# One-hot tables in PSUM and a backward scatter without a bounds check in the flow stage of a graph network

### What does this kernel compute?

```python
past, future = edge_index                     # src, dst; 400000 each
x_p, x_f = x[past], x[future]                 # rows of 32
flow_fwd = concat([x_f, x_p, edge_attr], 1)   # edge_attr: 16 wide
flow_bwd = concat([x_p, x_f, edge_attr], 1)
h = relu(concat([flow_fwd, flow_bwd], 0) @ Wf1 + bf1) @ Wf2 + bf2   # 64 wide
flow_total = segment_sum(h, concat([future, past], 0), 12500)
x = layernorm(x + mlp(flow_total))
```

### What does the change do?

Two things in the function `flow`. The two tables that the one-hot comparisons read (block numbers, and the column numbers twice over) are copied once into a bank of PSUM, and both comparisons read them there. The four backward scatters lose their bounds check; a masked slot now gets a place of its own in 2 x 512 spare rows behind the backward rows, from a table `spare` that GpSimd writes once.

```diff
--- before.py
+++ after.py
@@ -123,7 +123,7 @@
         s_ea16 = nc.dram_tensor("edges_ea16", (E + CH, EA), FP32).ap()
         h_dram = nc.dram_tensor("h_rows", (NB * P, C), FP32).ap()
         qp_dram = nc.dram_tensor("qp_rows", (NB * P, 2 * H), FP32).ap()
-        bwd_dram = nc.dram_tensor("backward_rows", (E + CHS, BW), FP32).ap()
+        bwd_dram = nc.dram_tensor("backward_rows", (E + CHS + 2 * CH, BW), FP32).ap()
         NCT, NCS = table_chunks(CH), table_chunks(CHS)
         tab_i = [nc.dram_tensor(f"chunk_tables_i{k}", (r, n), I32).ap() for k, r, n in ((0, 4, NCT), (1, 2, NCS))]
         tab_f = [nc.dram_tensor(f"chunk_tables_f{k}", (1, n), FP32).ap() for k, n in ((0, NCT), (1, NCS))]
@@ -1244,6 +1244,8 @@
         pq_win = two("pq_win", [P, 2 * H])
         fwd = two("fwd", [P, T, FW])
         bwd = two("bwd", [P, T, BW])
+        cols_p = own.enter_context(nc.psum_tensor(f"{tag}_cols_p", [P, 512], FP32))
+        blocks_p, col2_p = cols_p[:, 0:NB], cols_p[:, P:3 * P]
         rank_p = own.enter_context(nc.psum_tensor(f"{tag}_rank_p", [P, 512], FP32))
         hot_p = own.enter_context(nc.psum_tensor(f"{tag}_hot_p", [P, 512], FP32))
         ea_p = own.enter_context(nc.psum_tensor(f"{tag}_ea_p", [P, 512], FP32))
@@ -1253,9 +1255,10 @@
          relu_done, fwd_done, added, idx_ready, sent, ranked, rank_read) = (sem2(n) for n in (
              "loaded", "gathered", "keys_read", "ea_turned", "hot_s_ready", "hot_ready", "hot_turned", "turned_out",
              "hid_done", "relu_done", "fwd_done", "added", "idx_ready", "sent", "ranked", "rank_read"))
-        vec, init = sem("vec"), sem("init")
+        vec, init, spare_ready = sem("vec"), sem("init"), sem("spare_ready")
+        spare = two("spare", [P, T])
         begin_row = own.enter_context(nc.sbuf_tensor(f"{tag}_begin_row", [1, T, NB], FP32))
-        INIT = 9
+        INIT = 11
         block = own.enter_context(nc.Block())
 
         @block.sync
@@ -1284,7 +1287,7 @@
                 for j in range(T):
                     pool.indirect_dma_start(
                         out=bwd_dram[:, :], out_offset=bass.IndirectOffsetOnAxis(ap=idx[u][:, j:j + 1].bitcast(U32), axis=0),
-                        in_=bwd[u][:, j, :], in_offset=None, bounds_check=E - 1, oob_is_err=False,
+                        in_=bwd[u][:, j, :], in_offset=None,
                     ).then_inc(sent[u], 16)
 
             def gather(i, u):
@@ -1299,6 +1302,9 @@
                     ).then_inc(gathered[u], 16)
                 if started(i) or u:
                     send(*before(i, u))
+            for u in range(2):
+                nc.gpsimd.iota(spare[u][:, :], [[P, T]], base=E + CHS + u * CH, channel_multiplier=1,
+                               allow_small_or_imprecise_dtypes=True).then_inc(spare_ready, 1)
             n = turns_of(pool, loops, 0, 2)
             turns(pool, n, gather, send)
             for u in range(2):
@@ -1314,6 +1320,9 @@
                 nc.vector.memset(ea[u][:, :, EA:EA + 1], 1.0).then_inc(init, 1)
                 nc.vector.memset(bwd[u][:, :, H:H + 1], 1.0).then_inc(init, 1)
                 nc.vector.memset(fwd[u][:, :, H:FW], 1.0).then_inc(init, 1)
+            nc.vector.tensor_copy(blocks_p, col[:, 1:NB + 1]).then_inc(init, 1)
+            nc.vector.tensor_copy(col2_p, col2[:, :]).then_inc(init, 1)
+            dve.wait_ge(init, INIT)
 
             def add(i, u):
                 at = bass.ds(2 * i + u, 1)
@@ -1327,6 +1336,8 @@
                 f = F[:, bass.ds(upper * P + HW, HW)]
                 nc.vector.tensor_tensor(f, f, sum_p[u][0:FW, HW:P], ALU.add).then_inc(added[u], 1)
 
+            dve.wait_ge(spare_ready, 2)
+
             def keys(i, u):
                 begin(i, u)
                 dve.wait_ge(loaded[u], (i + 1) * 48)
@@ -1341,13 +1352,13 @@
                 nc.vector.tensor_copy(srcf[u][:, :], srci[u][:, :]).then_inc(keys_read[u], 1)
                 if started(i):
                     dve.wait_ge(ranked[u], 2 * i)
-                nc.vector.tensor_tensor(hot_s[u][:, :, :], col[:, 1:NB + 1].unsqueeze(1).to_broadcast([P, T, NB]),
+                nc.vector.tensor_tensor(hot_s[u][:, :, :], blocks_p.unsqueeze(1).to_broadcast([P, T, NB]),
                                         hm[u][:, :].unsqueeze(2).to_broadcast([P, T, NB]), ALU.is_equal).then_inc(hot_s_ready[u], 1)
                 if started(i):
                     dve.wait_ge(fwd_done[u], i)
 
                 shift = dve.value_load(row_shift[0:1, bass.ds(2 * i + u, 1)], min_val=0, max_val=HW)
-                nc.vector.tensor_tensor(hot[u][:, :, :], col2[:, bass.ds(shift, P)].unsqueeze(1).to_broadcast([P, T, P]),
+                nc.vector.tensor_tensor(hot[u][:, :, :], cols_p[:, bass.ds(shift + P, P)].unsqueeze(1).to_broadcast([P, T, P]),
                                         lo[u][:, :].unsqueeze(2).to_broadcast([P, T, P]), ALU.is_equal).then_inc(hot_ready[u], 1)
 
                 dve.wait_ge(ranked[u], 2 * i + 1)
@@ -1355,7 +1366,7 @@
                                         hot_s[u][:, :, :], ALU.mult).then_inc(rank_read[u], 1)
                 dve.wait_ge(rank_read[u], i + 1)
                 link(nc.vector.tensor_reduce(pos[u][:, :], sel[u][:, :, :], AX.X, ALU.add))
-                link(nc.vector.tensor_scalar(miss[u][:, :], m[u][:, :], -float(PAD), float(PAD), ALU.mult, ALU.add))
+                link(nc.vector.scalar_tensor_tensor(miss[u][:, :], m[u][:, :], 0.5, spare[u][:, :], ALU.is_lt, ALU.mult))
                 if started(i):
                     dve.wait_ge(sent[u], i * 16 * T)
                 nc.vector.tensor_tensor(idx[u][:, :], pos[u][:, :], miss[u][:, :], ALU.add).then_inc(idx_ready[u], 1)
```

### Where does the old version spend its time?

How to read it: one execution, slowest core, us unless ns; L and a number is a source line. 1 busy time by engine, 2 the same in 40 slices (tenths; PEclk the granted TensorE clock), 3 DMA queues, 4 the chain that set the end, 5 groups by cost and what they waited for, 6 DMA issues and landing times. The chain is left out here.

```text
span 17591.3 us, 272021 instructions
## 1 busy us (share of the span) xinstructions
PE 10503.8 (60%) x47182; PEld 7859.5 (45%) x47182; DVE 8641.2 (49%) x25191; ACT 3272.4 (19%) x10005; POOL 12134.6 (69%) x12750
## 2 busy tenths in 40 slices
PE   2545555544555555555666666666666666666698
PEld 2444444444444444444444444444444444444596
DVE  4555555556555555555433333334333333333485
ACT  1222222222000000001122222222222222222111
POOL 4777777774777777775477777777777777777500
PEclk8666666666555555555688888888888888888897
DMA  2111111112111111111111111111111111111253
GB/s 44 15 15 15 15 15 15 15 15 71 15 15 15 15 15 15 15 15 10 40 42 42 42 42 42 42 42 42 42 42 42 42 42 42 42 42 42 62 155 87
DMA packets 1841858, 629.25 MB, mean 36 GB/s; under 512 B 1581058, under 2 KB 1684546, under 8 KB 1840904
## 3 DMA queue, kind: packets, MB, share of 16 engines
q0 software_dynamic: 401408, 414.69, 10.6%
q1 hardware_dynamic: 1437326, 214.02, 7.8%
q10 hardware_dynamic: 3098, 0.29, 0.0%
HBM read 512.13 MB, written 149.54 MB: 38 GB/s over the span
## 5 line engine op out<-in xcount | busy, mean ns | idle before, releaser
L914 PE MATMUL conv_agg<-conv_wx,conv_hot 128*128 128x193 f32 (+1 forms) x12544 | 3938.8, 489 | 4009.2 <-DVE conv_wx L854 4009.2
L914 PEld LDWEIGHTS conv_agg<-conv_wx,conv_hot 128*128 128x128 f32 x12544 | 3262.3, 307 | 4685.1 <-DVE conv_wx L854 3540.4
L1285 POOL DMA_INDIRECT backward_rows<-flow_bwd,flow_idx x3136 | 3156.2, 1006 | 957.3 <-issue 954.7
L1296 POOL DMA_INDIRECT flow_qp<-qp_rows,flow_srci x3136 | 3011.6, 960 | 1116.0 <-issue 854.0
L822 POOL DMA_INDIRECT conv_rows<-h_rows,conv_srci x3136 | 2958.9, 944 | 1048.5 <-issue 913.2
L822 POOL DMA_INDIRECT conv_rows<-in_x,conv_srci x3136 | 2962.1, 945 | 1031.1 <-issue 937.1
L1443 PE MATMUL flow_hid_p<-flow_qp,ident 128*128 128x512 f32 x1568 | 1203.8, 859 | 1867.0 <-DMA flow_qp<-qp_rows,flow_srci 1865.7
L846 DVE TENSOR_TENSOR Z<-Z,conv_agg 64x193 f32 (+1 forms) x1568 | 518.8, 331 | 2775.3 <-PE conv_agg L914 2773.8
L854 DVE TENSOR_TENSOR conv_wx<-conv_rows,conv_wgt_p 128x768 f32<-128x768 f32 (+1 forms) x1568 | 1392.5, 888 | 529.3 <-DMA conv_rows<-h_rows,conv_srci 361.9
L1390 ACT ACTIVATE flow_hot_t<-flow_hot_p 128x512 f32<-128x512 f32 x784 | 468.2, 597 | 6133.4 <-PE flow_hot_p L1428 6133.4
L1419 PE MATMUL flow_sum_p<-flow_hot,flow_fwd 128*65 128x128 f32 x6272 | 1029.9, 317 | 824.9 <-ACT flow_fwd L1376 824.9
(11 more groups left out here) (248 smaller groups left out, 13554.6 us busy)
## 6 DMA issues: line engine op xcount, KB each, us to landing
bwd_rows<-backward_rows SPq DMA_DIRECT2D x436, 264.0 KB
conv_rows<-in_x,conv_srci POOLq DMA_INDIRECT x3136
conv_rows<-h_rows,conv_srci POOLq DMA_INDIRECT x3136
flow_qp<-qp_rows,flow_srci POOLq DMA_INDIRECT x3136
backward_rows<-flow_bwd,flow_idx POOLq DMA_INDIRECT x3136
conv_srci<-edges_src SPq DMA_DIRECT2D x1568, 2.0 KB
conv_dsti<-edges_dst SPq DMA_DIRECT2D x1568, 2.0 KB
conv_ea<-edges_ea SPq DMA_DIRECT2D x1568, 6.0 KB
```

The source lines that it names most:

```text
L914: last = nc.tensor.matmul(agg[u][:, 0:W], hot[u][:, j, :], wx[u][:, j, :], start=(j == 0), stop=(j == T - 1))
L1285: pool.indirect_dma_start(out=bwd_dram[:, :], out_offset=bass.IndirectOffsetOnAxis(ap=idx[u][:, j:j + 1].bitcast(U32), axis=0), in_=bwd[u] ...
L1296: pool.indirect_dma_start(out=qp[u][:, j, :], out_offset=None, in_=qp_dram[:, :], in_offset=bass.IndirectOffsetOnAxis(ap=srci[u][:, j:j + ...
```

### How long did it take before?

| | before |
|---|---|
| time, median of 3 | 17593.59 us |
| profiled execution: its own time, span | 17593.14 us, 17591.3 us |
| GpSimd (POOL) busy in the span | 12134.6 us (69%) |
| flow stage, 9000 to 12000 us: POOL busy | 2290.66 of 3000 us |
| same stretch: TensorE, VectorE (DVE), ScalarE busy | 1998.03, 1193.30, 623.94 us |
| same stretch: granted TensorE clock, DMA share | 0.83, 0.19 |
| `flow_hot` comparison, DVE, 128x512 | 700 ns |
| `conv_hot` comparison, DVE, 128x512, table in PSUM | 688 ns |

### What happened to the run time?

New time over old: 0.9953, so close to no change.

The changed kernel takes 17506.09 us, median of five runs (17504.08 to 17519.83), against 17593.59 before: 87.5 us less. The ratio is 0.9953, with a 95% interval of 0.9939 to 0.9966. So it is faster by about half a per cent, the way that was forecast, with a gain less than half of the 190 us that were forecast.

A forecast was written before the change was run, and what follows sets the result against it. GpSimd's eight calls per chunk were taken to bound the flow stage. The check's 125 us and the tables' 45 to 80 us made about 190 us off 17593.6 us: 17405 us predicted, range 17345 to 17540.

The forecast's parts named there:

- GpSimd bounds the stage: Flow stage: GpSimd's four scatters and four gathers per chunk set the pace; only shortening these eight calls counts, not VectorE's changed operations.
- The gaps of 0.30 us between the calls: Flow stage: GpSimd's own issue gap, about 0.30 us ahead of each call, was to stay.
- a bounds check costs 0.04 us in a scatter: Flow stage's four scatters: undisturbed scatter over undisturbed gather, 0.04 us, put down to the check; 4 x 0.04 x 784 = 125 us.
- a second case: Flow scatters: the 0.04 us belongs to scattering itself, not the check; only the tables' share is left, near 17530 us.
- its two cases: Flow stage: either check and tables together gain about 190 us, or only the tables' share is left, near 17530 us.
- the price of a check can be read off the difference between two kinds of call: Flow stage: undisturbed scatter 0.98 us against late gather 0.94; the 0.04 us between them was read as the check's cost.
- the comparisons slow GpSimd by 0.06 to 0.1 us in a chunk: Flow stage: one-hot comparison out of SBUF slows GpSimd while both run; PSUM tables should remove this, 45 to 80 us.

### Why the prediction had the direction and missed the size

The main cause of the gain: GpSimd issues eight indirect DMAs in each of the flow stage's 784 chunks, one behind the other with a gap of about 0.30 us ahead of each, and the change made these calls shorter. Their busy time fell by 79.4 us in the scatters and 8.2 us in the gathers, 87.6 us against a measured gain of 87.5. With the check taken away alone the kernel gained 53 us (17542.56), with the tables moved to PSUM alone 29 us (17566.62). About 190 us had been forecast: 125 for the check and 45 to 80 for the tables.

- **That GpSimd bounds the stage, so that each nanosecond of its calls counts and VectorE's own times do not.** Right. The gaps of 0.30 us between the calls stayed, as forecast, and two additional VectorE comparisons of 0.69 us in each chunk, read from PSUM, left the time where it was (17507.18 us against 17506.09).
- **That a bounds check costs 0.04 us in a scatter, 125 us in all.** This step failed, and it is the larger miss. The 0.04 us was the difference between an undisturbed scatter (0.98 us) and an undisturbed gather (0.94), and it was put down to the check, though the two also differ in direction. Without the check the undisturbed scatters took 0.969 instead of 0.982 us: the check is worth 0.013 us there, and 0.025 us is what a scatter takes more than a gather (0.944). With 0.019 and 0.009 us in the first two scatters and 0.005 and 0.007 in the first two gathers, removing it brought 53 us. The prediction named a second case, that the 0.04 us belongs to scattering itself, with about 17530 us. The measured 17506.09 lies between its two cases, and neither had the parts right: the second gave the check nothing and the tables 65 us, where they brought 53 and 29.
- **That the price of a check can be read off the difference between two kinds of call.** This is why the step failed. A check put on the four gathers, in which it drops nothing, cost 0.050 to 0.056 us in each and, with 0.031 us more in the first scatter behind them, 193.5 us in all (17699.62 us). Why it is about four times dearer on a gather than on a scatter is open. It would fit that a call does two jobs side by side and ends with the longer, and that in a scatter the job without the indices hides most of the check; no run tried this. The Trainium skill says on "GPSIMD Engine Reference", in the section "When to use GPSIMD", that a pair of cores makes the descriptors, one those of the reads and the other those of the writes; no run here shows these cores.
- **That the comparisons slow GpSimd by 0.06 to 0.1 us in a chunk, 45 to 80 us.** This step failed too: the effect is real, its size and its manner were wrong. The tables alone brought 0.037 us in a chunk, 29 us. The prediction took the whole excess of the first scatter (1.02 us) and the second (1.00) over the third (0.98) for contention. With the tables in PSUM that excess is still there, 1.022 and 1.002 us with the check. In the very chunk that it was read from, the comparison started 0.01 us behind the first scatter (at 12001.00 and 12000.99 us), and the two scatters' 1.02 and 1.00 us are no more than that. The excess comes with the change from gathers to scatters: when the last gather of a chunk was put behind a scatter, it went from 0.945 to 0.962 us, the two scatters behind it took 0.997 and 0.987 us instead of 0.984 and 0.969, and the kernel took 44 us more (17549.73). What causes it there was not sought.
- **What contention there is, is a wait and not a slowing.** A comparison with both inputs in SBUF holds up a scatter that starts while it runs, for about what is left of it less 0.13 us; one that begins later costs the scatter nothing. Two more such comparisons in each chunk cost 251 us (17756.99), on the one scatter that started under them (1.298 us for 0.984); the same two with the table in PSUM cost nothing. In the kernel before, 278 of 631 first scatters and 60 second ones started under a comparison, and the others took no longer than with the tables in PSUM. The Trainium skill states on "SBUF — State Buffer", in the section "Who interferes with whom", that a VectorE instruction with two inputs in SBUF contends with a GpSimd instruction that reads SBUF, and that the order of issue decides which of the two is blocked. The traces agree: a scatter that came second took 1.50 us where 0.98 is usual, and a comparison that started beside the start of a scatter took 0.71 us where 0.69 is usual.

### What carries over to other kernels?

When a stage is bound by one engine's string of short calls, take the price of a call by its place in the string, over many turns, before you put a difference down to a neighbour: here some 60% of the excess that looked like contention (0.060 of 0.097 us in a chunk) stayed when the neighbour's tables had moved. A difference between two kinds of call prices no single feature of either; the same feature cost 0.013 us in one kind and 0.050 in the other. If GpSimd's calls bound the time, keep one input of the VectorE operations beside them in PSUM, above all of those that can be running when a call starts; this was shown here for indirect scatters.

### What did the runs show that was not expected?

- A bounds check costs 0.050 to 0.056 us in an indirect gather of 128 rows (0.943 to 0.993 us for a late one) and 0.013 us in an undisturbed scatter (0.982 to 0.969 without it).
- The first call behind calls of the other kind is longer: without checks by 0.032 us for a scatter (1.002 against 0.969) and 0.039 us for a gather (0.982 against 0.943), the second one by 0.015 and 0.017 us. With a check on the scatters the first gather's excess was 0.044 us (0.987 against 0.943), with a check on the gathers the first scatter's was 0.066 (1.033 against 0.967), so it depends on both kinds. Its cause was not sought.
- One VectorE comparison of 0.69 us with both inputs in SBUF can cost GpSimd 0.52 us or nothing, by where it falls. In the kernel before most fell harmlessly, which is why moving the tables brought only 29 us.
